# Two products put between q and the output projection on TensorE, and the PSUM banks changed round

## The chip, the cores and the metric

The kernel runs on one core of one Trainium2 chip, in one launch, with inputs and output in HBM as float32. The metric is the device time of one execution in microseconds (us). Engine names follow the profile: PE is TensorE, DVE is VectorE, ACT is ScalarE, POOL is GpSimd, SP is SyncE (which issues DMAs here).

## The reference, cut to what matters

x has the shape (4, 2048, 512), the context (4, 128, 384); there are 16 heads of 32 columns.

```python
def xattn(x, context):
    q = x @ w_q + b_q
    k = context @ w_k + b_k
    v = context @ w_v + b_v            # each split into 16 heads of 32
    weights = softmax(einsum('bqhd,bkhd->bhqk', q, k) / sqrt(32))
    return einsum('bhqk,bkhd->bqhd', weights, v).reshape(B, Lq, 512) @ w_o + b_o

def ffn(x):
    real = x @ cos(theta + theta_noise)
    imag = x @ sin(phi + phi_noise)
    return sqrt(real * real + imag * imag)

x = x + xattn(layernorm(x), ctx)
x = x + ffn(layernorm(x))
```

## The kernel before, in words

The 8192 rows of x are cut into 32 tiles of 256 rows (two halves of 128, `SUB` = 2). Each float32 product is made of three matmuls: both operands are split into a high and a low part ("hi" and "lo"), and high times high, high times low and low times high are added up in PSUM (`product3`, L862). Such a product over 512 input columns is 12 matmuls. ACT writes the high parts, DVE the low parts.

A step s works on four tiles at once: the attention and the output projection of tile s, q and the maxima of the scores of tile s+1 (`q_tile`), the first layer norm of tile s+2 (`t1`), the feed-forward part of tile s-1 (`ffn`). Steps run from -2 to 33; those from 2 to 29 are seven turns of a loop of four steps. Each engine has its own program, written out by hand, and the engines meet in semaphores alone. In a step PE does, in this order: pair scores and values of tile s (L906, L916) with the four q products of tile s+1 among and behind them (`q_group`, L922); then the first half of the output projection (`output_projection(0)`, which waits until DVE has written the last low part of the attention output, `att_ready`, L751); four maximum products (`scores_for_max`, L967: q against all keys, for the row maxima that the softmax subtracts); the second half of the output projection; two maximum products; the feed-forward product 0 (cos, first half); two maximum products; most of feed-forward product 1 (sin, first half); two small transposes of the row maxima (L1034); the rest of product 1; product 2; the transposes of tile s+2 into PSUM (`transposes(0)`, L984, which waits for `xn1_ready`); two pair scores of the next tile; product 3; the transposes of tile s (`transposes(1)`, L984, which waits for `xn2_ready`). Then the next step begins.

Behind its attention chain (L747 to L768) and the low parts of q (L783), DVE does in this order: the residual sum and the layer-norm statistics of the first half (`residual(0)`, L715, which waits for `output_projection(0)`; `row_stats`, L697), two maxima (L722), `residual(1)`, two maxima, the statistics of the second half, four maxima, the statistics of tile s+2 (`x_stats`, L709, L703), its normalisation (`normalise`, L691, part 0, which makes `xn1_ready`), the aggregate of tile s (L703), the first sum of squares (L728), the low parts of the transposed tile s+2 (L738), the normalisation of tile s (L691, part 1, which makes `xn2_ready`), the second sum of squares and the first low part of the transposed tile s (L738).

POOL does, per step: two sums that make the result of tile s-2 (L437), the inverse deviation of tile s+2 and then that of tile s (`inverse_deviation`, L430 and L432, each fed by an aggregate on DVE), and, behind these, two sums that add the bias row to x (L454). ACT takes the exponentials and logarithms, the high parts of q (L589), one load of x (L553), the squares (L529), the negated maxima (L610), the key mask (L621) and the high parts of the transposed tiles (L540).

Four PSUM banks (`gen`) are shared by all of this. Their use is fixed by the tuples in L56: q in 0 and 1, the output projection in 2 and 3, the four feed-forward products in 0, 1, 3, 2, the row maxima in 2, the transposes in 0, 1 and 0, 3. A product that takes a bank waits for the semaphore of whoever read it last: `sq_done` (ACT's squares), `x2_ready` (DVE's residual), `q_ready` (the low parts of q).

Of the kernel before, what the change touches and what calls it, by code (L numbers as in the profile page):

```python
# [32 lines left out]
SUB = T // P  # L33
# [4 lines left out]
NG = NH // HG  # L38
# [14 lines left out]
CONSTS = 5  # L53
STACK_CONSTS = 2

Q_BANK, WO_BANK, FFN_BANK, MAXT_BANK, TR1_BANK, TR2_BANK = (0, 1), (2, 3), (0, 1, 3, 2), 2, (0, 1), (0, 3)  # L56
V_BANK = (2, 3, 2, 3)
EXP_LN_SET = "natural_log_exp_and_others"
ANGLE_TILES = 2 * FT
# [6 lines left out]
FIRST = -2  # L66
# [32 lines left out]
def wait(eng, sem, tile, per, n):  # L99

    if not tile.static:
        eng.wait_ge(sem, tile.count(per, n))
    elif tile.c * per + n > 0:
        eng.wait_ge(sem, min(tile.c * per + n, NT * per))


def is_step(s, c):
    return s.static and s.c == c
# [7 lines left out]
def loaded_early(tile):  # L116

    return tile.static and 0 <= tile.c <= 2
# [14 lines left out]
def xattn_ffn(nc, x, ctx_768, w_q, b_q, w_k, b_k, w_v, b_v, w_o, b_o, theta, phi, theta_noise, phi_noise, out):  # L133
    with ExitStack() as stack:
# [6 lines left out]
        def sem(name):  # L141
            return stack.enter_context(nc.semaphore(name))
# [81 lines left out]
        wlo_ready = sem("wlo_ready")  # L224
# [10 lines left out]
        bn2_done = sem("bn2_done")  # L235
# [19 lines left out]
        maxt_mm = sem("maxt_mm")  # L255
# [11 lines left out]
        att_ready = sem("att_ready")  # L267
        wo_mm = sem("wo_mm")
        x2_ready = sem("x2_ready")
        tr2_mm = sem("tr2_mm")  # L270
        xt2_hi = sem("xt2_hi")
        xt2_ready = sem("xt2_ready")
        ffn_mm = sem("ffn_mm")
        sq_done = sem("sq_done")
# [10 lines left out]
        def smax_bank(i):  # L285

            bank = (scores, values_sums)[i % 4 // 2][:, i % 2]
            return bank.rearrange("p a t -> p (a t)")
# [3 lines left out]
        def angle_source(c):  # L292

            f = c % FT
            return (theta, theta_noise, wcos, f) if c < FT else (phi, phi_noise, wsin, f)
# [352 lines left out]
        def _(dve):  # L648
# [18 lines left out]
            def trig_rest(c):  # L667
                _, _, w, f = angle_source(c)
                dve.wait_ge(trig_hi, c + 1)
                dve.tensor_tensor(w[:, 1, f], angle_in[c][:, 0], w[:, 0, f].bitcast(F32),  # L670
                                  ALU.subtract).then_inc(trig_lo, 1)

            def values_in(b):
                dve.wait_ge(v_mm, b + 1)
                dve.tensor_tensor(v_sb[:, b], gen[:, V_BANK[b], :], bv_row, ALU.add).then_inc(v_ready, 1)
# [7 lines left out]
            def step(s):  # L683
                q_tile, t1, ffn = s + 1, s + 2, s + -1
# [10 lines left out]
                def row_stats(tile, part, w, ready, done):  # L695
                    wait(dve, ready, tile, SUB, w + 1)
                    dve.bn_stats(stats[:, SUB * part + w], xres[:, tile.batch, w]).then_inc(done, 1)  # L697

                def aggregate(tile, part, done, ready):
                    wait(dve, done, tile, SUB, SUB)  # L700
                    dve.sem_inc(passed, 1)
                    for w in range(SUB):
                        last = dve.bn_aggr(meanvar[:, SUB * part + w], stats[:, SUB * part + w])  # L703
                    last.then_inc(ready, 1)

                def x_stats():
                    dve.wait_ge(x_loaded[t1.batch], 16 * (t1.chunk + 1))
                    for w in range(SUB):
                        dve.bn_stats(stats[:, w], xres[:, t1.batch, w]).then_inc(bn_done, 1)  # L709
                    aggregate(t1, 0, bn_done, stats1_ready)  # L710

                def residual(w):

                    wait(dve, wo_mm, s, SUB, w + 1)
                    dve.tensor_tensor(xres[:, s.batch, w], gen[:, WO_BANK[w], :], xres[:, s.batch, w],  # L715
                                      ALU.add).then_inc(x2_ready, 1)

                def maxima(some):
                    for i in some:
                        w, g = i // NG, i % NG  # L720
                        wait(dve, smax_mm, q_tile, SUB * NG, i + 1)
                        dve.tensor_reduce(rowmax[:, w].rearrange("p (j g) -> p g j", g=NG)[:, g],  # L722
                                          smax_bank(i).rearrange("p (j k) -> p j k", j=HG),
                                          AX.X, ALU.max).then_inc(max_ready, 1)
# [61 lines left out]
                        last.then_inc(q_ready, 1)  # L786
                if is_step(t1, 2):
                    x_stats()
                if s.exists:
                    wait(dve, xb_ready, s, 1, 1)  # L790
                    residual(0)
                    row_stats(s, 1, 0, x2_ready, bn2_done)
                if q_tile.exists:
                    wait(dve, maxt_mm, s, 1, 1)
                    if is_step(s, FIRST + 1):
                        values_in(1)
                    maxima(range(2))
                if s.exists:
                    residual(1)
                if q_tile.exists:  # L800
                    maxima(range(2, 4))
                    if is_step(s, FIRST + 1):
                        trig_rest(3)
                        x_stats()
                        values_in(2)
                if s.exists:
                    row_stats(s, 1, 1, x2_ready, bn2_done)
                if q_tile.exists:
                    maxima(range(4, SUB * NG))
                    if is_step(s, FIRST + 1):  # L810
                        trig_rest(4)
                        values_in(3)
                if t1.exists and (is_step(t1, 0) or not loaded_early(t1)):
                    x_stats()
                if is_step(s, 0):
# [39 lines left out]
                if is_step(s, FIRST + 1):  # L855
                    reduce_angle(5)

            steps(dve, step)

        @block.tensor  # L860
        def _(pe):
# [34 lines left out]
            def step(s):  # L896
                q_tile, t1, ffn = s + 1, s + 2, s + -1
# [72 lines left out]
                def feed_forward(u, k_tiles=range(FT)):  # L970
                    w, weights = u // 2, wsin if u % 2 else wcos
                    if is_step(ffn, 0) and u < 2:
                        pe.wait_ge(trig_lo, FT * (u + 1))
                    last = product3(gen[:, FFN_BANK[u], :], lambda a, f: xt2[:, a, f, P * w:P * (w + 1)],
                                    lambda b, f: weights[:, b, f], k_tiles)
                    if FT - 1 in k_tiles:
                        last.then_inc(ffn_mm, 1)
# [9 lines left out]
                def output_projection(w):  # L987

                    product3(gen[:, WO_BANK[w], :], lambda a, f: att_t[:, a, f, P * w:P * (w + 1)],
                             lambda b, f: wo[:, b, f]).then_inc(wo_mm, 1)  # L990

                if ffn.exists and not q_tile.exists:
                    wait(pe, xt2_ready, ffn, 2, 2)
                    wait(pe, sq_done, s + -2, 2 * SUB, 2 * SUB)
                    feed_forward(0)
                    feed_forward(1)
                if s.exists:
                    if is_step(s, 0):  # L1000
                        pe.wait_ge(wlo_ready, 2)
                    wait(pe, att_ready, s, NG, NG)
                    wait(pe, sq_done, s + -2, 2 * SUB, 2 * SUB)
                    wait(pe, xt2_ready, ffn, 2, 2)
                    output_projection(0)
                if q_tile.exists:
                    wait(pe, kmask_ready, q_tile, 1, 1)
                    wait(pe, q_hi, q_tile, 2, 2)
# [1 line left out]
                    wait(pe, exp_done, s, PAIRS, PAIRS)  # L1010
                    scores_for_max(range(4))
                if s.exists:
                    output_projection(1)
                if is_step(s, FIRST + 1):
                    v_product(2)
                if q_tile.exists:
                    scores_for_max(range(4, 6))
                    wait(pe, q_ready, q_tile, 2, 2)
                if ffn.exists and q_tile.exists:
                    wait(pe, xt2_ready, ffn, 2, 2)  # L1020
                    feed_forward(0)
                if q_tile.exists:
                    scores_for_max(range(6, SUB * NG))
                if is_step(s, FIRST + 1):
# [4 lines left out]

                if q_tile.exists:  # L1030
                    wait(pe, max_ready, q_tile, SUB * NG, SUB * NG)
                    wait(pe, x2_ready, s, SUB, 1)
                    for w in range(SUB):
                        last = pe.transpose(gen[0:NH, MAXT_BANK, P * w:P * (w + 1)], rowmax[:, w], ident[:])  # L1034
                    last.then_inc(maxt_mm, 1)
                if ffn.exists and q_tile.exists:
                    feed_forward(1, range(FT - 1, FT))
                if ffn.exists:
                    wait(pe, x2_ready, s, SUB, SUB)
                    feed_forward(2)  # L1040
                if is_step(s, FIRST):
                    pe.wait_ge(ktlo_ready, 2)
                if t1.exists:
                    wait(pe, xn1_ready, t1, 1, 1)
                    wait(pe, sq_done, ffn, 2 * SUB, 2)
                    transposes(0, TR1_BANK, tr1_mm)
                if q_tile.exists and starts_early(q_tile):
# [1 line left out]
                    pair_scores(q_tile, 1)  # L1049
                if ffn.exists:  # L1050
                    wait(pe, negmax_ready, q_tile, 1, 1)
                    wait(pe, sq_done, s + -2, 2 * SUB, 2 * SUB)
                    feed_forward(3)
                if s.exists:
                    wait(pe, xn2_ready, s, 1, 1)
# [31 lines left out]
```

## Time and profile before

| | |
|---|---|
| device time, median of 3 runs | 1190.66 us (1188.81 to 1191.61) |
| span of the profiled execution | 1184.3 us, 21609 instructions |
| PE busy | 1105.9 us (93%) |
| DVE busy | 828.1 us (70%) |
| ACT busy | 646.2 us (55%) |
| POOL busy | 285.8 us (24%) |
| mean granted TensorE clock | 0.976 of full speed |

The span runs from the first to the last instruction of one execution, which the profiler recorded; the page gives no device time of that execution beside its span. Idle time of an engine is put down to the event that ended it. A busy PE is not PE at its peak, since the ends of matmuls are modelled: a matmul row overlaps the next by about 0.16 us. The rows on which the prediction rests stand in a section of their own below.

### The profile page before, as it was taken

How to read it: one execution, taken by the hardware profiler on the slowest of the kernel's cores; microseconds unless marked ns; L12 is line 12 of the kernel's file. 1: busy time of each engine (PE TensorE's matmuls, PEld its weight loads, DVE VectorE, ACT ScalarE, POOL GpSimd, SP SyncE). 2: the span in 40 equal slices, each digit the busy share in tenths (PEclk: the TensorE clock that was granted, in tenths of full speed). 3: DMA queues.
4: the chain of work that ended last, by engine and by line, in shares of the span. 5: the costliest groups of instructions: out<-in, count | busy, mean ns of one | idle time of the engine just before them, and what ended most of it. 6: DMA issues, size and time to landing. Idle time of an engine off the chain costs nothing.

```text
span 1184.3 us, 21609 instructions
## 1 busy us (share of the span) xinstructions
PE 1105.9 (93%) x7292; PEld 858.9 (73%) x7292; DVE 828.1 (70%) x1714; ACT 646.2 (55%) x1178; POOL 285.8 (24%) x304
## 2 busy tenths in 40 slices
PE   4787999998999899999999989999999999999997
PEld 2465777776777777776777767777677767777775
DVE  6896767775776767675777767777677757777753
ACT  4365555555655455664555566555466635556642
POOL 6492122211212212221221222122022212112211
PEclk8888999999999999999999999999999999999999
DMA  6941233331133333123333312333321233332210
GB/s 223 244 104 29 52 90 90 90 91 55 51 77 90 92 91 87 57 55 74 90 90 90 89 36 59 91 90 91 91 71 54 57 92 90 90 89 73 57 51 38
DMA packets 35568, 98.26 MB, mean 83 GB/s; under 512 B 9344, under 2 KB 10368, under 8 KB 35072
## 3 DMA queue, kind: packets, MB, share of 16 engines
q1 hardware_dynamic: 30992, 80.51, 25.5%
q10 hardware_dynamic: 4464, 16.25, 4.9%
q8 instruction: 70, 1.15, 0.4%
q14 instruction: 42, 0.34, 0.1%
HBM read 25.96 MB, written 16.78 MB: 36 GB/s over the span
## 4 chain that ended last, share of the span: by engine, by line
PE 76%; DVE 15%; issue 3%; ACT 3%; DMA 2%; POOL 1%; SPq 0%; POOLq 0%; ACTq 0%; DVEq 0%
PE gen L866 51%; PE values_sums L916 9%; PE scores L906 6%; DVE att_t L751 5%; PE gen L984 5%; PE scores L967 2%; PE values_sums L967 2%; DVE att L760 2%; DVE att_t L747 2%; DVE rden L764 2%; DVE att L768 1%; ACT rden L521 1%; ACT rden L516 1%; DMA xres<-in_x_dram 1%; DMA kstack<-att_t 1%
## 5 line engine op out<-in xcount | busy, mean ns | idle before, releaser
L529 ACT ACTIVATE squares<-gen 128x512 f32<-128x512 f32 x128 | 76.5, 599 | 342.6 <-PE gen L866 339.2
L866 PE MATMUL gen<-wo,att_t 128*128 128x512 f32 x768 | 192.6, 399 | 18.9 <-DVE att_t L751 18.9
L866 PEld LDWEIGHTS gen<-xt,wq 128*128 128x128 f32 x1536 | 185.4, 189 | 27.5 <-issue 27.5
L866 PE MATMUL gen<-xt,wq 128*128 128x256 f32 x1536 | 198.8, 285 | 0.0
L866 PE MATMUL gen<-wsin,xt 128*128 128x512 f32 x768 | 196.4, 399 | 0.0
L866 PE MATMUL gen<-wcos,xt 128*128 128x512 f32 x768 | 189.9, 396 | 2.5 <-DVE xt L738 1.7
L437 POOL TENSOR_TENSOR xres<-xres,squares 128x512 f32<-128x512 f32 x62 | 83.8, 1373 | 415.0 <-ACT squares L578 415.0
L866 PEld LDWEIGHTS gen<-wo,att_t 128*128 128x128 f32 x768 | 141.9, 188 | 56.9 <-DVE att_t L751 16.4
L866 PEld LDWEIGHTS gen<-wcos,xt 128*128 128x128 f32 x768 | 144.0, 188 | 38.2 <-DVE xt L738 2.0
L866 PEld LDWEIGHTS gen<-wsin,xt 128*128 128x128 f32 x768 | 140.1, 188 | 30.1
L511 ACT ACTIVATE probs<-scores 128x512 f32<-128x512 f32 x256 | 139.0, 599 | 35.4 <-PE scores L906 35.1
L430 POOL TENSOR_TENSOR vareps<-meanvar,eps 128x2 f32<-128x2 f32 x64 | 21.8, 340 | 441.4 <-DVE meanvar L703 441.4
L760 DVE TENSOR_TENSOR att<-values_sums,rden 128x256 f32<-128x256 f32 x128 | 53.9, 421 | 105.0 <-ACT rden L521 103.6
L738 DVE TENSOR_TENSOR xt<-gen,xt 128x512 fp32r<-128x512 f32 x128 | 84.8, 684 | 50.8 <-ACT xt L540 50.6
L906 PE MATMUL scores<-qstack,kstack 97*128 97x256 f32 x512 | 95.2, 310 | 17.9 <-issue 15.8
L906 PEld LDWEIGHTS scores<-qstack,kstack 97*128 97x128 f32 x512 | 73.2, 200 | 35.5 <-issue 21.4
L691 DVE TENSOR_SCALAR xn<-xres,meanvar,rstd 128x512 f32<-128x512 f32 x128 | 71.5, 599 | 32.6 <-POOL rstd L432 32.6
L715 DVE TENSOR_TENSOR xres<-gen,xres 128x512 f32<-128x512 f32 x64 | 44.3, 691 | 71.4 <-PE gen L866 71.3
L751 DVE TENSOR_TENSOR att_t<-att,att_t 128x256 fp32r<-128x256 f32 x128 | 88.1, 688 | 1.1
L916 PE MATMUL values_sums<-probs,v_sb 128*32 128x256 f32 x1024 | 85.3, 406 | 1.8 <-DVE att L768 1.3
L621 ACT ACTIVATE kmask<-kstack 32x512 fp32r<-32x512 f32 x128 | 80.2, 626 | 6.0 <-DMA kstack<-att_t 4.9
L916 PE MATMUL values_sums<-probs,ones 128*32 128x256 f32 x1024 | 82.1, 393 | 0.0
(107 smaller groups left out, 1478.1 us busy)
## 6 DMA issues: line engine op xcount, KB each, us to landing
qstack<-qt SPq DMA_DIRECT2D x384, 128.0 KB, 4.4
xres<-in_x_dram ACTq DMA_DIRECT2D x31, 512.0 KB, 4.7
out_dram<-xres SPq DMA_DIRECT2D x31, 512.0 KB, 2.8
kstack<-att_t SPq DMA_DIRECT2D x8, 256.0 KB, 8.2
probs<-in_L_xattn_w_q_dram SPq DMA_DIRECT2D x1, 1024.0 KB, 5.5
probs<-in_L_xattn_w_o_dram SPq DMA_DIRECT2D x1, 1024.0 KB, 5.2
kstack<-xt SPq DMA_DIRECT2D x4, 256.0 KB, 9.9
probs<-in_ctx_dram SPq DMA_DIRECT2D x1, 768.0 KB, 4.6
```

The source lines that it names most:

```text
L437: pool.tensor_tensor(xres[:, done.batch, w], xres[:, done.batch, w], sq_real[:, w], ALU.add).then_inc(result_ready, 1)
L511: act.activation(probs[:, k % 4], scores[:, k % 2], ACT.Exp, scale=SCALE).then_inc(exp_done, 1)
L529: act.activation(sq_imag if u % 2 else sq_real[:, u // 2], gen[:, FFN_BANK[u], :], ACT.Square).then_inc(sq_done, 1)
L621: last = act.activation(kmask[HD * j:HD * (j + 1), :, j, :], kstack[0:HD, j, :, t1.batch, :].bitcast(F32), ACT.Copy)
L691: last = dve.tensor_scalar(xn[:, part, w], xres[:, tile.batch, w], meanvar[:, r, 0:1], rstd[:, r:r + 1], ALU.subtract, ALU.mult)
L738: dve.tensor_tensor(xt[:, 1, 2 * k:2 * k + 2].rearrange("p f t -> p (f t)"), gen[:, banks[k], :], xt[:, 0, 2 * k:2 * k + 2].rearrange("p f ...
L751: dve.tensor_tensor(att_t[:, 1, g], att[:, g % 2], att_t[:, 0, g].bitcast(F32), ALU.subtract).then_inc(att_ready, 1)
L760: dve.tensor_tensor(a, values_sums[:, g % 2, 1], r, ALU.mult).then_inc(newton_a, 1)
L866: last = pe.matmul(out_, left(a, f), right(b, f), start=(f == 0 and n == 0), stop=(f == FT - 1 and n == 2))
L906: last = pe.matmul(scores[:, k % 2, i], kstack[0:KROWS, j0 + i, g, tile.batch], qstack[0:KROWS, j0 + i, g], start=True, stop=True)
L916: last = pe.matmul(values_sums[HD * j:HD * (j + 1), g % 2, part], ones[:] if part else v_sb[:, s.batch, HD * h:HD * (h + 1)], probs[:, (2 ...
L984: last = pe.transpose(gen[:, banks[k], at:at + P], xn[:, part, w, P * f:P * (f + 1)], ident[:])
```

## The change

On PE, feed-forward product 0 now stands right behind the q products, and the first four maximum products behind it, ahead of the first half of the output projection; the second half of the output projection takes the place where product 0 stood, behind maximum products 4 and 5. On DVE, the first four maxima come first, then the residual sum and the statistics of the first half, then the other four maxima, then the residual sum and the statistics of the second half. The output projection moves to banks 3 and 0, the feed-forward products to 2, 1, 3 and 2, and the waits follow the banks. No instruction of an engine is added or taken away except waits.

```diff
-Q_BANK, WO_BANK, FFN_BANK, MAXT_BANK, TR1_BANK, TR2_BANK = (0, 1), (2, 3), (0, 1, 3, 2), 2, (0, 1), (0, 3)
+Q_BANK, WO_BANK, FFN_BANK, MAXT_BANK, TR1_BANK, TR2_BANK = (0, 1), (3, 0), (2, 1, 3, 2), 2, (0, 1), (0, 3)
 # DVE
-                if s.exists:
-                    wait(dve, xb_ready, s, 1, 1)
-                    residual(0)
-                    row_stats(s, 1, 0, x2_ready, bn2_done)
                 if q_tile.exists:
                     wait(dve, maxt_mm, s, 1, 1)
 ...
-                    maxima(range(2))
-                if s.exists:
-                    residual(1)
-                if q_tile.exists:
-                    maxima(range(2, 4))
+                    maxima(range(4))
 ...
                 if s.exists:
-                    row_stats(s, 1, 1, x2_ready, bn2_done)
+                    wait(dve, xb_ready, s, 1, 1)
+                    residual(0)
+                    row_stats(s, 1, 0, x2_ready, bn2_done)
                 if q_tile.exists:
                     maxima(range(4, SUB * NG))
 ...
+                if s.exists:
+                    residual(1)
+                    row_stats(s, 1, 1, x2_ready, bn2_done)
                 if t1.exists and (is_step(t1, 0) or not loaded_early(t1)):
                     x_stats()
 # PE
-                if ffn.exists and not q_tile.exists:
+                if ffn.exists:
                     wait(pe, xt2_ready, ffn, 2, 2)
                     wait(pe, sq_done, s + -2, 2 * SUB, 2 * SUB)
                     feed_forward(0)
+                if ffn.exists and not q_tile.exists:
                     feed_forward(1)
-                if s.exists:
-                    if is_step(s, 0):
-                        pe.wait_ge(wlo_ready, 2)
-                    wait(pe, att_ready, s, NG, NG)
-                    wait(pe, sq_done, s + -2, 2 * SUB, 2 * SUB)
-                    wait(pe, xt2_ready, ffn, 2, 2)
-                    output_projection(0)
 ...
                     scores_for_max(range(4))
                 if s.exists:
-                    output_projection(1)
+                    if is_step(s, 0):
+                        pe.wait_ge(wlo_ready, 2)
+                    wait(pe, att_ready, s, NG, NG)
+                    output_projection(0)
 ...
                     scores_for_max(range(4, 6))
                     wait(pe, q_ready, q_tile, 2, 2)
-                if ffn.exists and q_tile.exists:
-                    wait(pe, xt2_ready, ffn, 2, 2)
-                    feed_forward(0)
+                if s.exists:
+                    output_projection(1)
 ...
                     wait(pe, max_ready, q_tile, SUB * NG, SUB * NG)
-                    wait(pe, x2_ready, s, SUB, 1)
+                    wait(pe, sq_done, ffn, 2 * SUB, 1)
 ...
                 if ffn.exists:
-                    wait(pe, x2_ready, s, SUB, SUB)
+                    wait(pe, x2_ready, s, SUB, 1)
                     feed_forward(2)
 ...
                     wait(pe, xn1_ready, t1, 1, 1)
+                    wait(pe, x2_ready, s, SUB, SUB)
                     wait(pe, sq_done, ffn, 2 * SUB, 2)
                     transposes(0, TR1_BANK, tr1_mm)
 ...
                     wait(pe, negmax_ready, q_tile, 1, 1)
-                    wait(pe, sq_done, s + -2, 2 * SUB, 2 * SUB)
+                    wait(pe, sq_done, ffn, 2 * SUB, 1)
                     feed_forward(3)
```

## Rows read from the trace of the kernel before

**Rows 1.** The chain that ended last, shares of the span by engine.

```profile
PE 76%; DVE 15%; issue 3%; ACT 3%; DMA 2%; POOL 1%; SPq 0%; POOLq 0%; ACTq 0%; DVEq 0%
```

**Rows 2.** Waits of PE: waited for, us in total, times, longest us.

```profile
PE gen L866 <- DVE att_t L751: 18.9, 30, 1.9
...
PE gen L984 <- DVE xn L691: 5.3, 3, 2.3
```

**Rows 3.** Timeline of PE in one step: start us, us, operation [idle before <-releaser].

```profile
529.51 3.07 PE L866 MATMUL gen<-wo,att_t 128*128 128x512 f32 x12 [0.55 <-DVE att_t L751]
532.42 0.63 PE L967 MATMUL scores<-kmask,qt 128*128 128x512 f32 x2
...
533.35 2.96 PE L866 MATMUL gen<-wo,att_t 128*128 128x512 f32 x12
536.15 0.62 PE L967 MATMUL scores<-kmask,qt 128*128 128x512 f32 x2
...
539.41 0.62 PE L967 MATMUL values_sums<-kmask,qt 128*128 128x512 f32 x2
...
545.69 1.04 PE L984 MATMUL gen<-ident,xn 128*128 128x128 f32 x8
...
549.85 1.09 PE L984 MATMUL gen<-ident,xn 128*128 128x128 f32 x8
```

**Rows 4.** Timeline of DVE in the same step.

```profile
527.91 1.55 DVE L751 TENSOR_TENSOR att_t<-att,att_t 128x256 fp32r<-128x256 f32 x1
...
532.69 0.69 DVE L715 TENSOR_TENSOR xres<-gen,xres 128x512 f32<-128x512 f32 x1 [1.03 <-PE gen L866]
533.42 0.69 DVE L697 BATCH_NORM_STATS2 stats<-xres 128x6 f32<-128x512 f32 x1
...
536.35 0.69 DVE L715 TENSOR_TENSOR xres<-gen,xres 128x512 f32<-128x512 f32 x1 [1.05 <-PE gen L866]
536.96 1.28 DVE L722 TENSOR_REDUCE rowmax<-values_sums 128x4 f32<-128x512 f32 x2
...
541.13 1.27 DVE L709 BATCH_NORM_STATS2 stats<-xres 128x6 f32<-128x512 f32 x2
...
543.91 1.00 DVE L691 TENSOR_SCALAR xn<-xres,meanvar,rstd 128x512 f32<-128x512 f32 x2 [1.09 <-POOL rstd L432]
...
548.48 1.24 DVE L691 TENSOR_SCALAR xn<-xres,meanvar,rstd 128x512 f32<-128x512 f32 x2
```

**Rows 5.** Timeline of POOL in the same step.

```profile
527.89 2.72 POOL L437 TENSOR_TENSOR xres<-xres,squares 128x512 f32<-128x512 f32 x2 [12.63 <-ACT squares L578]
...
546.43 2.55 POOL L454 TENSOR_TENSOR xres<-xres,bo_row 128x512 f32<-128x512 f32 x2
```

**Rows 6.** Timeline of ACT in the same step.

```profile
529.13 1.57 ACT L589 ACTIVATE qt<-gen,bq_col 128x256 fp32r<-128x256 f32 x4
```

**Rows 7.** Timeline of all engines around the end of the step before.

```profile
512.70 2.56 POOL L454 TENSOR_TENSOR xres<-xres,bo_row 128x512 f32<-128x512 f32 x2
...
513.32 1.29 DVE L738 TENSOR_TENSOR xt<-gen,xt 128x512 fp32r<-128x512 f32 x2 [1.40 <-ACT xt L540]
...
514.52 1.49 DVE L691 TENSOR_SCALAR xn<-xres,meanvar,rstd 128x512 f32<-128x512 f32 x2
...
516.14 1.09 PE L984 MATMUL gen<-ident,xn 128*128 128x128 f32 x8
...
516.88 0.60 ACT L540 ACTIVATE xt<-gen 128x512 fp32r<-128x512 f32 x1 [0.21 <-PE gen L984]
```

**Rows 8.** Timeline of DVE in step 0 and of PE in step 31.

```profile
88.87 0.69 DVE L715 TENSOR_TENSOR xres<-gen,xres 128x512 f32<-128x512 f32 x1 [1.05 <-PE gen L866]
...
1158.87 3.08 PE L866 MATMUL gen<-wcos,xt 128*128 128x512 f32 x12 [0.78 <-DVE xres L715]
```

**Rows 9.** Stretches behind two loop turns: busy time by engine, granted clock, DMA share, GB/s.

```profile
692.84:701.00 8.16, 8.14 (x93) 5.36 (x94) 4.22 (x12) 6.39 (x15) 0.00 (x0) 1.00 0.02 5
830.85:839.00 8.15, 8.13 (x76) 4.98 (x80) 3.46 (x9) 5.29 (x12) 0.00 (x0) 0.79 0.02 5
```

More of the change, by code:

```diff
@@ L788, in step @@
                     x_stats()
+                if q_tile.exists:
+                    wait(dve, maxt_mm, s, 1, 1)
+                    if is_step(s, FIRST + 1):
+                        values_in(1)
+                    maxima(range(4))
+                    if is_step(s, FIRST + 1):
+                        trig_rest(3)
+                        x_stats()
+                        values_in(2)
                 if s.exists:
@@ L793, in step @@
                 if q_tile.exists:
-                    wait(dve, maxt_mm, s, 1, 1)
-                    if is_step(s, FIRST + 1):
-                        values_in(1)
-                    maxima(range(2))
-                if s.exists:
-                    residual(1)
-                if q_tile.exists:
-                    maxima(range(2, 4))
[L802 to L805, printed above, removed]
-                if s.exists:
-                    row_stats(s, 1, 1, x2_ready, bn2_done)
-                if q_tile.exists:
                     maxima(range(4, SUB * NG))
```

## The prediction

> **What bounds the kernel now.** I read the chain that ended last first: PE carries 76% of it and DVE 15% [rows 1]. So the kernel is bound by the stream of PE and by what holds that stream up. The waits of PE come second: in the steady steps there is one that returns, on the last low part of the attention output, 18.9 us in 30 waits, the longest 1.9 (the reader is to see how few the others are: the transposes waited for xn only 3 times) [rows 2]. Third, the timelines of one step show what stands around that wait, and how close behind PE the other chains run [rows 3 to 6].
>
> **What the change takes away.** The number of matmuls stays; only the order moves. Ahead of the output projection PE now has feed-forward product 0 and four maximum products: 2.80 us (one product, from 533.35 to 536.15) and 0.93 (from 532.42 to 533.35) [rows 3]. That is 3.7 us of cover against a wait of 0.55, so it goes whole. Without the 1.9 of step 0, which I count below, the wait is (18.9 - 1.9) / 29 = 0.59 on average [rows 2]. Two things go with it: a matmul that does not wait starts 0.16 before the modelled end of the one before (529.51 + 3.07 = 532.58 against 532.42), and the product behind the wait takes 2.91 us where the next takes 2.80 [rows 3]. Together 0.59 + 0.16 + 0.11 = **0.86 us per step**.
>
> Do the moved products wait themselves? Product 0 needs the second low part of the transposed tile, which DVE writes in the middle of the attention chain. The maximum products need the high parts of q, which ACT has at 529.13 + 1.57 = 530.70 [rows 6]; PE would come to them at 529.51 - 0.70 + 2.80 = 531.6. Both cost nothing; the cover is 0.9 us. DVE begins its maxima as they arrive and is through with the first four (two take 1.28 [rows 4]) about 2.5 us later, at 534.1, before the first half of the projection ends at about 535.5; so the statistics of that half are not held up, and maxima 4 and 5 are read before PE sends 6 and 7. The row-maximum transposes now wait for the square of product 0, which has from 531.6 to 541.2 to be made. No DMA is moved; the queues of SP and POOL get the same list. I take zero for all of these, with bounds of 0 and the 0.9 above for the q parts.
>
> **What it adds on DVE, first stall.** Before, the residual sum of the second half and its statistics came between the maxima. Now both stand behind the last maximum, and the statistics of tile s+2 stand behind them. So count from the start of maximum products 6 and 7 on PE (539.41 in these rows). PE reaches the transposes of tile s+2 6.28 us later (545.69) [rows 3], before and after the change alike, since the same instructions lie between. DVE now needs, from the same instant: the first of the two products, 0.62 less one product's 0.23 (0.93 / 4) [rows 3], and 0.04 for the signal (a projection half ends at 533.35 + 2.96 = 536.31, the residual starts at 536.35): 0.43. Two maxima at a pitch of 0.60 each, 1.19. The residual sum and the wait for its own result, 0.73 (532.69 to 533.42). The statistics, 0.59 (two take 1.27, one 0.68) [rows 4]. From x_stats to the end of the normalisation 541.13 to 544.91, 3.78 [rows 4], POOL's part included. Sum 6.72; with 0.1 for the signal to PE (0.13 in the step before: 514.52 + 1.49 = 516.01 against 516.14 [rows 7]) 6.82. **PE waits 0.54 where before it had 0.78 to spare** (544.91 against 545.69), and transposes behind a wait take 1.09 for 1.04 [rows 3, 7]: 0.59 per step. Bounds: 0.45 without a signal, 0.65 with one more 0.1 in DVE's chain.
>
> **Second stall.** The normalisation of tile s hangs on the first one through POOL. POOL's two bias sums start 1.52 us behind the end of the first normalisation (544.91 to 546.43) [rows 4, 5]. The second normalisation ends 0.74 us behind POOL's last sum here (548.48 + 1.24 = 549.72 against 546.43 + 2.55 = 548.98 [rows 4, 5]) and 0.75 behind it in the step before (516.01 against 515.26 [rows 7]), though it had lain beside POOL for 0.50 us in the one and for 0.74 in the other. So beside POOL's sum it makes no progress at all. The coupling is there before the change: in that step the second transposes could start only 0.13 behind this end. Now, from the end of the first normalisation: the transposes start at 0.1, ACT's first high part 0.74 later (516.14 to 516.88) and lasts 0.60, two low parts take 1.20 (513.32 to 514.52) [rows 7]; the second normalisation is asked for at 0.1 + 0.74 + 0.60 + 0.02 + 1.20 = 2.66. POOL's first sum ends at 1.52 + 1.28 = 2.80, so the request falls into the first of the two sums, where before it fell into the second. What happens then is in the trace: the last low part of the attention output is asked for at 527.91, 0.02 behind the start of POOL's result sums, and ends at 529.46, which is 0.29 behind the end of POOL's first (527.89 + 1.28 = 529.17), and POOL's pair takes 2.72 instead of 2.55 [rows 4, 5]. DVE gets in between the two. So the first half of the normalisation ends at 2.80 + 0.29 = 3.09, POOL's pair at 1.52 + 2.72 = 4.24, and the second half, which waits for it, at 4.53; PE can start at 4.63. PE comes there 4.16 us behind the start of the first transposes (545.69 to 549.85 [rows 3]), 4.21 with their slower run: at 4.31. **Second stall 0.32, and 0.05 for the transposes: 0.37 per step**; bounds 0 (both halves get in) and 0.65 (neither).
>
> The Trainium skill's page "SBUF — State Buffer", section "Who interferes with whom", says that VectorE and GpSimd share one pair of ports, that whoever issues first holds it for the whole instruction, and that the other blocks fully. The rows above agree with it (0.74 and 0.75 whatever the overlap); by the two normalisation rows alone the second stall would be 0.65, by the rule held instruction by instruction it is 0.37, which is the value that I carry.
>
> **The sum.** Per step -0.86 + 0.59 + 0.37 = +0.10. Steps 2 to 29 have all parts: 28 x 0.10 = +2.8 us. Step 30 has no tile s+2, hence no first stall and no bias sums: -0.86. In step 31 feed-forward product 2 now waits for the first half's residual alone: 0.78 of waiting, 0.16 and 0.11 as above [rows 8], -1.05. In step 0 DVE is the one that PE waits for, and it no longer idles 1.05 before the second residual [rows 8]: -1.05. Together 2.8 - 0.9 - 1.0 - 1.0 = -0.1 us on a span of 1184.3. The record has no device time of that execution; the median of the runs, 1190.66, is 6.4 above the span, and I carry these 6.4 over: **1190.5 us, no change**. (A difference below 0.2%, 2.4 us, can't be told from none here.) The gain does not vanish because the wait was cheap; it is given back at two later places.
>
> **Rivals.** (1) The second normalisation comes too late for the gap between POOL's sums. It decides at 0.14 us: if it is asked for later than 2.80 behind the first, both halves run behind the whole pair, as in every step before. Then the second stall is 0.65, a step +0.38, and the whole 28 x 0.38 - 2.9 = +7.7: 1198.4 us, slower. For it: 0.14 is little. Against: every term of the 2.66 is from a row. (2) The second stall does not appear, because both halves get through before POOL's second sum, or POOL starts later: 28 x (-0.27) - 2.9 = -10.5, 1180.2 us. For it: one instruction gets in in each step; against: POOL's second sum is by then itself waiting. (3) The first stall does not appear, because the chain from the last maximum to the transposes is shorter than I think: 28 x (-0.86) - 2.9 = -27, 1163.7 us. Against it stand 6.72 us of rows against 6.28. That the wait on the attention output stays is no rival: 3.7 us of cover against 1.9 at most.
>
> Beside these the loop's turns scatter. Behind one turn the granted clock was 1.00 of full speed (2.4 GHz) over 8.2 us, behind another 0.79, part of it at 1.2 GHz [rows 9]: 0.21 x 8.15 = 1.7 us for each of the six jumps back. One or two of them falling otherwise are 2 to 3 us, as wide as the spread of the runs before.
>
> **Chances.** The forecast 0.50, rival 1 0.23, rival 2 0.14, rival 3 0.08, another loss (a stall at the turns, a later low part of q) 0.05. The forecast's own range is 1187 to 1195: within 0.2% 0.31, faster 0.10, slower 0.09. Rival 1 gives 0.22 slower and 0.01 same, rivals 2 and 3 0.21 faster and 0.01 same, the last 0.03 slower, 0.02 same. In all faster 0.31, same 0.35, slower 0.34. The range that leaves out rival 3 and the far end of rival 1 is 1177 to 1201.
>
> **What would show it.** The wait on L751 gone from PE's list. In its place a wait of the transposes for xn in nearly every step, some 0.5 us for tile s+2 and 0.2 to 0.4 for tile s. POOL's bias pair at 2.7 us instead of 2.55 if the normalisation gets in between; 2.55, with the normalisation ending 0.74 behind it, says rival 1. No xn wait before the second transposes says rival 2, none at all rival 3. The forecast is wrong if PE's waits for xn sum to under 10 us or over 35.

## The result, and the profile after

The changed kernel took 1201.32 us in the median of 4 runs (1197.18 to 1208.04), the kernel before 1190.37; the ratio is 1.0099, 95% interval 1.0063 to 1.0135. Eight more runs of it, set against 25 of the kernel before, gave 1197.30 and 1.0061 (1.0038 to 1.0083). It is slower by 7 to 11 us; 1190.5 was forecast, with a range from 1177 to 1201.

The chain of waits of the changed kernel, shares by engine, has less of PE and more of DVE, POOL and "issue" than before [rows 1]:

```profile
PE 64%; DVE 18%; issue 7%; POOL 6%; ACT 3%; DMA 2%; SPq 1%; DVEq 0%; POOLq 0%; ACTq 0%
```

In its waits of PE (columns as in [rows 2]) the wait on `att_t` is gone. The transposes wait for xn 61 times where it was 3:

```profile
PE gen L981 <- DVE xn L691: 27.0, 61, 4.3
```

One step of the changed kernel, all engines (to be read beside [rows 3 to 5]). Product 0 starts with no idle time behind the q products, and both stalls stand where the prediction put them:

```profile
502.52 2.97 PE L863 MATMUL gen<-wcos,xt 128*128 128x512 f32 x12
...
505.33 0.63 PE L964 MATMUL scores<-kmask,qt 128*128 128x512 f32 x2
...
512.32 0.63 PE L964 MATMUL values_sums<-kmask,qt 128*128 128x512 f32 x2
512.76 1.29 DVE L722 TENSOR_REDUCE rowmax<-values_sums 128x4 f32<-128x512 f32 x2 [0.82 <-PE values_sums L964]
...
513.96 0.68 DVE L715 TENSOR_TENSOR xres<-gen,xres 128x512 f32<-128x512 f32 x1
514.68 0.69 DVE L697 BATCH_NORM_STATS2 stats<-xres 128x6 f32<-128x512 f32 x1
...
515.29 1.27 DVE L709 BATCH_NORM_STATS2 stats<-xres 128x6 f32<-128x512 f32 x2
...
518.05 1.01 DVE L691 TENSOR_SCALAR xn<-xres,meanvar,rstd 128x512 f32<-128x512 f32 x2 [1.09 <-POOL rstd L432]
...
519.12 1.09 PE L981 MATMUL gen<-ident,xn 128*128 128x128 f32 x8 [0.34 <-DVE xn L691]
...
519.81 1.08 ACT L540 ACTIVATE xt<-gen 128x512 fp32r<-128x512 f32 x2
...
520.58 2.75 POOL L454 TENSOR_TENSOR xres<-xres,bo_row 128x512 f32<-128x512 f32 x2
...
521.65 1.97 DVE L691 TENSOR_SCALAR xn<-xres,meanvar,rstd 128x512 f32<-128x512 f32 x2
...
523.75 1.09 PE L981 MATMUL gen<-ident,xn 128*128 128x128 f32 x8 [0.25 <-DVE xn L691]
```

From the maximum products (512.32) to the end of the first normalisation (519.06) it takes 6.74 us; 6.72 was forecast. The second normalisation is asked for 2.59 behind that (forecast 2.66), inside POOL's first bias sum; it then takes 1.97 us where it took 1.24 [rows 4], and POOL's pair takes 2.75 where it took 2.55 [rows 5]: DVE got in between the two sums. It ends 4.56 behind the first (forecast 4.53).

In the first step behind a jump of the loop it goes otherwise. PE starts 0.23 behind the first normalisation (451.00), not 0.06; the second is asked for 2.75 behind it instead of 2.59 and misses the gap, by little: POOL's first sum ended about 0.05 later (452.52 + 1.28 = 453.80, half of the pair). POOL's pair keeps its 2.56, and the normalisation ends 0.73 behind the pair:

```profile
449.99 1.01 DVE L691 TENSOR_SCALAR xn<-xres,meanvar,rstd 128x512 f32<-128x512 f32 x2 [1.09 <-POOL rstd L432]
...
451.23 1.09 PE L981 MATMUL gen<-ident,xn 128*128 128x128 f32 x8 [0.51 <-DVE xn L691]
...
452.52 2.56 POOL L454 TENSOR_TENSOR xres<-xres,bo_row 128x512 f32<-128x512 f32 x2
...
453.75 2.06 DVE L691 TENSOR_SCALAR xn<-xres,meanvar,rstd 128x512 f32<-128x512 f32 x2
...
455.94 1.09 PE L981 MATMUL gen<-ident,xn 128*128 128x128 f32 x8 [0.34 <-DVE xn L691]
```

Over the 12 us behind a jump back, the granted clock of the kernel before was 0.86 at five jumps and 1.00 at one; in the changed kernel it was 0.86 at five and 0.72 at one, and in its second profile (e13, below) 0.86 at four, 0.76 and 0.72. At each of these jumps PE had been idle for 2.5 to 3.0 us. Two of the six stretches of the changed kernel (columns as in [rows 9], the clock is the third number from the end):

```profile
279.15:291.15 12.00, 11.98 (x113) 8.32 (x114) 6.57 (x19) 8.81 (x17) 0.00 (x0) 0.86 0.02 4
419.61:431.61 12.00, 11.98 (x100) 7.65 (x101) 5.08 (x15) 7.33 (x16) 0.00 (x0) 0.72 0.01 3
```

### The profile page after: what moved, and what is told of

Its sections match the earlier page's. It is cut to its first block, busy times and chain, and to the rows that moved or that the text cites. A ratio compares the mean times of both kernels' runs of the same rounds, so it can differ in the third digit from the quotient of the medians.

```text
span 1195.4 us, 21592 instructions
## 1 busy us (share of the span) xinstructions
PE 1115.1 (93%) x7292; PEld 857.7 (72%) x7292; DVE 855.6 (72%) x1714; ACT 650.9 (54%) x1178; POOL 290.6 (24%) x304
## 4 chain that ended last, share of the span: by engine, by line
PE 64%; DVE 18%; issue 7%; POOL 6%; ACT 3%; DMA 2%; SPq 1%; DVEq 0%; POOLq 0%; ACTq 0%
PE gen L863 39%; PE values_sums L913 11%; DVE xn L691 6%; PE scores L903 5%; PE gen L981 5%; DVE xt L738 3%; DVE stats L709 3%; PE scores L964 2%; DVE rowmax L722 2%; PE values_sums L964 2%; POOL rstd L432 2%; ACT xt L540 2%; DVE xres L715 1%; DMA kstack<-att_t 1%; DMA squares<-in_L_ffn_phi_noise_dram 1%
## 5 line engine op out<-in xcount | busy, mean ns | idle before, releaser
L863 PEld LDWEIGHTS gen<-xt,wq 128*128 128x128 f32 x1536 | 185.0, 188 | 26.7 <-issue 26.7
L863 PE MATMUL gen<-wo,att_t 128*128 128x512 f32 x768 | 189.5, 395 | 0.0
L610 ACT ACTIVATE negmax<-gen 16x256 fp32r<-16x256 f32 x32 | 12.0, 374 | 215.3 <-PE gen L1027 215.3
L691 DVE TENSOR_SCALAR xn<-xres,meanvar,rstd 128x512 f32<-128x512 f32 x128 | 92.9, 768 | 32.5 <-POOL rstd L432 32.5
L903 PE MATMUL scores<-qstack,kstack 97*128 97x256 f32 x512 | 96.7, 314 | 18.1 <-issue 16.6
L722 DVE TENSOR_REDUCE rowmax<-values_sums 128x4 f32<-128x512 f32 x128 | 82.3, 685 | 25.3 <-PE values_sums L964 25.3
L981 PE MATMUL gen<-ident,xn 128*128 128x128 f32 x512 | 72.2, 286 | 27.0 <-DVE xn L691 27.0
L981 PEld LDWEIGHTS gen<-ident,xn 128*128 128x128 f32 x512 | 57.2, 145 | 53.7 <-issue 26.8
L722 DVE TENSOR_REDUCE rowmax<-scores 128x4 f32<-128x512 f32 x128 | 82.0, 683 | 12.6 <-PE scores L964 12.6
```

The lines of the kernel that those rows point to most:

```text
L691: last = dve.tensor_scalar(xn[:, part, w], xres[:, tile.batch, w], meanvar[:, r, 0:1], rstd[:, r:r + 1], ALU.subtract, ALU.mult)
L863: last = pe.matmul(out_, left(a, f), right(b, f), start=(f == 0 and n == 0), stop=(f == FT - 1 and n == 2))
L903: last = pe.matmul(scores[:, k % 2, i], kstack[0:KROWS, j0 + i, g, tile.batch], qstack[0:KROWS, j0 + i, g], start=True, stop=True)
L981: last = pe.transpose(gen[:, banks[k], at:at + P], xn[:, part, w, P * f:P * (f + 1)], ident[:])
```

## The experiments

The theory A: the 0.8 us per step that the change takes from PE's wait is given back at two waits for xn, the first made by DVE's new order, the second by POOL's bias sums, which hold up the normalisation. The rival B: the loss sits in the start, in the clock and at the jumps, and DVE's order has no part. More rivals are named in the expectations.

The table has all kernels. A step is counted in its profile from the start of the second transposes to that of the next: inside a turn (the usual value), and over a jump back (mean). "To the clock" is the mean over the runs of time x (1 - mean granted clock), which each run records: an estimate of what the lower clock cost, if PE is the bound throughout. The kernel before ran beside each of them; its own mean there was 26.7 to 29.7 us, and its median 1188.4 to 1190.4. The ratios are against these runs; the first row has those beside e10 to e13.

| kernel | median us | ratio to before (95%) | step | over a jump | to the clock |
|---|---|---|---|---|---|
| before | 1190.1 (25 runs) | | 33.72 | 38.04 | 29.7 |
| changed | 1201.3 | 1.0099 (1.0063 to 1.0135) | 33.90 | 38.90 | 37.6 |
| e13 changed, again | 1197.3 | 1.0061 (1.0038 to 1.0083) | 33.90 | 39.21 | 32.8 |
| e1 statistics first | 1165.6 | 0.9808 (0.9773 to 0.9843) | 32.94 | 37.48 | 28.3 |
| e2 bias sums later | 1175.8 | 0.9888 (0.9864 to 0.9911) | 33.42 | 37.79 | 25.0 |
| e3 both | 1158.1 | 0.9753 (0.9720 to 0.9786) | 32.87 | 36.52 | 24.9 |
| e4 before, bias sums later | 1181.9 | 0.9937 (0.9918 to 0.9957) | 33.65 | 37.42 | 24.8 |
| e6 bias sums in halves | 1188.1 | 0.9975 (0.9957 to 0.9992) | 33.46 | 39.42 | 37.1 |
| e7 DVE's order alone | 1226.1 | 1.0310 (1.0269 to 1.0350) | 34.69 | 40.77 | 34.3 |
| e8 before, long turns | 1174.1 | 0.9866 (0.9849 to 0.9882) | 33.72 | 38.29 | 23.5 |
| e9 changed, long turns | 1175.8 | 0.9870 (0.9853 to 0.9888) | 33.90 | 38.77 | 21.2 |
| e10 both, long turns | 1143.0 | 0.9600 (0.9571 to 0.9628) | 32.88 | 36.48 | 22.2 |
| e11 last step of a turn | 1187.1 | 0.9968 (0.9952 to 0.9984) | 33.90, 32.95 | 38.41 | 28.3 |
| e12 second step of a turn | 1187.5 | 0.9981 (0.9963 to 0.9999) | 33.90, 32.94 | 38.86 | 29.1 |
| e14 before, no loop | 1162.6 | 0.9763 (0.9734 to 0.9792) | 33.62 | | 19.8 |
| e15 changed, no loop | 1166.5 | 0.9798 (0.9772 to 0.9824) | 33.87 | | 20.1 |
| e16 both, no loop | 1133.6 | 0.9527 (0.9501 to 0.9553) | 32.80 | | 17.7 |

**e1, the statistics of tile s+2 ahead of the second residual** (they then fill DVE's wait for POOL's inverse deviation):

```diff
-                if s.exists:
-                    residual(1)
-                    row_stats(s, 1, 1, x2_ready, bn2_done)
                 if t1.exists and (is_step(t1, 0) or not loaded_early(t1)):
                     x_stats()
+                if s.exists:
+                    residual(1)
+                    row_stats(s, 1, 1, x2_ready, bn2_done)
```

> The changed kernel with one edit on VectorE: the statistics of tile s+2 stand ahead of the second residual sum and its statistics, not behind them. Theory A (the change's gain of 0.81 us per step is given back at two stalls that VectorE's new order makes): the normalisation of tile s+2 comes 1.1 us earlier, the wait of the first transposes goes, the second transposes wait 0.1 to 0.2 us, as now and then before; steps of 33.0 us instead of 33.9, about 1169 us. Rival B (the loss sits in the start and in the clock behind the loop's turns, and the order of VectorE does not matter): within 5 us of the changed kernel's 1201. Rival C (the changed banks slow the products): 1201 less the first stall only where products get no shorter; product time 2.80 would be seen to be longer.

It took 1165.6 us, steps of 32.94 (two took 33.88 and 33.46). In its timeline the residual lies in the 1.09 us in which DVE otherwise waits for POOL, the first normalisation ends at 439.81, 0.77 before PE takes it, and neither transposes wait:

```profile
435.92 1.27 DVE L709 BATCH_NORM_STATS2 stats<-xres 128x6 f32<-128x512 f32 x2
437.35 0.25 DVE L703 BATCH_NORM_AGGREGATE meanvar<-stats 128x2 f32<-128x6 f32 x2 [0.16 <-DVE stats L709]
437.51 0.66 DVE L715 TENSOR_TENSOR xres<-gen,xres 128x512 f32<-128x512 f32 x1
...
438.82 0.99 DVE L691 TENSOR_SCALAR xn<-xres,meanvar,rstd 128x512 f32<-128x512 f32 x2
...
440.58 1.04 PE L981 MATMUL gen<-ident,xn 128*128 128x128 f32 x8
...
444.75 1.09 PE L981 MATMUL gen<-ident,xn 128*128 128x128 f32 x8
```

The products keep their length: from the wcos product to the next start in the changed kernel it is 505.33 - 502.52 = 2.81 us, against 2.80 for a product before, so the banks cost nothing that shows (rival C falls). Rival B falls for the steps.

**e2, the bias sums one step later, and e3, both edits:**

```diff
+                biased = s + 1
+                if biased.exists:
+                    if is_step(biased, 0):
+                        pool.wait_ge(rows_loaded, 32)
+                    wait(pool, xn1_ready, biased, 1, 1)
+                    for w in range(SUB):
+                        last = pool.tensor_tensor(xres[:, biased.batch, w], xres[:, biased.batch, w], bo_row[:], ALU.add)
+                    last.then_inc(xb_ready, 1)
                 if is_step(s, FIRST):
                     add_noise(0)
 ...
-                    wait(pool, xn1_ready, new, 1, 1)
-                    for w in range(SUB):
-                        last = pool.tensor_tensor(xres[:, new.batch, w], xres[:, new.batch, w], bo_row[:], ALU.add)
-                    last.then_inc(xb_ready, 1)
```

> The changed kernel with one edit on GpSimd: the two bias sums of tile s+2 are made one step later, behind the result sums, where VectorE has no instruction that they hold up. Theory A: the second normalisation takes 1.0 us instead of 2.0, the wait of the second transposes (0.25 idle, 0.46 with its edges) goes, the first stays; steps of 33.45 us, about 1187 us. Rival B: no change from 1201. A rival to the port as cause (the second transposes wait for the inverse deviation or for ScalarE's copies): the wait stays, 1201.

> Both edits on the changed kernel: the statistics of tile s+2 ahead of the second residual, and the bias sums one step later. Theory A: neither wait on xn, none on the attention output, steps of 32.9 us, 1163 to 1167 us, faster than both kernels. Rival B: near 1201.

In e2 the first transposes still wait (0.34 us in the usual step; the rows are from the first step behind a jump, where it is 0.50 as in the changed kernel), the second normalisation takes 1.00 us, and the second transposes start without a wait:

```profile
437.88 1.09 PE L984 MATMUL gen<-ident,xn 128*128 128x128 f32 x8 [0.50 <-DVE xn L694]
...
440.40 1.00 DVE L694 TENSOR_SCALAR xn<-xres,meanvar,rstd 128x512 f32<-128x512 f32 x2
...
442.08 1.03 PE L984 MATMUL gen<-ident,xn 128*128 128x128 f32 x8
```

The step is 33.42 (33.45 expected), e3's 32.87 (32.9 expected), 0.85 below the kernel before. So the second stall is worth 33.90 - 33.42 = 0.48, the first 33.42 - 32.87 = 0.55. The medians lie 5 to 11 us below what I expected for e2 and e3; that part goes with less time lost to the clock (25.0 and 24.9 us lost to it, the changed kernel 32.8 to 37.6).

**e7, DVE's new order in the kernel before:** the diff of the change for DVE, nothing else.

> The kernel before with the change's order of VectorE alone (maxima ahead of the first residual, both residuals' statistics behind the maxima); TensorE and the banks as before. Theory A: the wait on the attention output stays (0.55 idle), both new waits on xn come beside it (0.34 and 0.25 idle): 1.0 us per step more, about 1218 us. Rival B: 1190, since TensorE's order is as before. If the stalls come from TensorE's order and not from VectorE's: 1190 too.

Its waits of PE have the old wait and the new ones side by side (the row on "issue" is idle time at the jumps, 16.6 us in the changed kernel), and the step is 34.69, 0.97 more (1.0 expected):

```profile
PE gen L981 <- DVE xn L691: 26.2, 61, 4.2
PE scores L903 <- issue: 21.6, 7, 4.6
PE gen L863 <- DVE att_t L751: 17.0, 29, 0.7
```

So the new waits come from DVE's order and not from PE's. The median is 8 us above what I expected; a step over a jump grew by 2.73 us, not by 0.97.

**e4, the bias sums later in the kernel before, and e6, each bias sum of the changed kernel in two halves:**

```diff
                     for w in range(SUB):
-                        last = pool.tensor_tensor(xres[:, new.batch, w], xres[:, new.batch, w], bo_row[:], ALU.add)
+                        for h in (slice(0, D // 2), slice(D // 2, D)):
+                            last = pool.tensor_tensor(xres[:, new.batch, w, h], xres[:, new.batch, w, h], bo_row[:, h], ALU.add)
```

> The kernel before with the bias sums on GpSimd one step later, and nothing else. Theory A: there the second transposes do not wait, so taking GpSimd's sums away from the normalisation gains nothing in a step (33.72 us as before), at most 0.2 in the odd step that waited; 1186 to 1190 us against some 1188. Rival (the bias sums cost in every step, whatever VectorE's order): 0.4 us per step less, about 1177 us, as in the changed kernel.

> The changed kernel with each of GpSimd's two bias sums cut into two of half the columns, at the same place. If the block lasts as long as one GpSimd instruction (theory A), VectorE gets in at each quarter: the second normalisation ends about 3.9 us behind the first instead of 4.56, the wait of the second transposes goes, steps of 33.45 us, 1176 to 1185. If VectorE is slowed for as long as GpSimd works at all, the cut changes nothing or adds the cost of two more instructions: 33.9 to 34.2 us per step, 1201 to 1208.

In e6 POOL works longer (3.20 us), yet the second normalisation takes 1.54 and the second transposes do not wait:

```profile
483.35 3.20 POOL L455 TENSOR_TENSOR xres<-xres,bo_row 128x256 f32<-128x256 f32 x4
...
484.42 1.54 DVE L693 TENSOR_SCALAR xn<-xres,meanvar,rstd 128x512 f32<-128x512 f32 x2
...
486.11 1.07 PE L983 MATMUL gen<-ident,xn 128*128 128x128 f32 x8
```

The block ends with the POOL instruction, not with POOL's work: 33.46 us per step, as expected, though the median (1188.1) is above the 1176 to 1185 expected, with 37.1 us lost to the clock. In e4 the step is 33.65, near the 33.72 of theory A and far from the rival's 33.3: in the kernel before the bias sums cost 0.07 us per step. Its median lies 8.5 us below before, most of it over the jumps and in the clock. As a time it is between the two expectations and decides nothing.

**e8 to e10, eight steps in a turn (two jumps for six); e11 and e12, the edit of e1 in one step of each turn; e13, the changed kernel again.** The body of `steps` goes over `2 * NB` steps and 3 turns; in e11 and e12 the edit holds where `s.c % NB` is 1 or 3.

> The kernel before with eight steps in a turn of the loop instead of four, so that there are two jumps back, not six. A jump costs 4.3 us there (38.0 against 33.72), so 17 us less: about 1171 us. If the instructions' loading binds elsewhere in the longer body, less.

> The changed kernel with eight steps in a turn. Theory A with the turns as part of the loss (a jump costs 5.0 us there, 0.7 more than before, since the stalls ahead of it lengthen the stretch at half clock): 20 us less, about 1181 us, and 8 to 9 us above the kernel before with the same long turns. If the turns have no part in the loss: 11 us or more above it.

> Both edits (statistics first, bias sums a step later) on the changed kernel and eight steps in a turn: 1158 less four jumps of 3.6 us, 1141 to 1146 us, the fastest of all.

> The changed kernel with the statistics of tile s+2 ahead of the second residual (the edit that takes the waits on xn away) in the last step of each turn of the loop alone, the one in front of the jump back: 7 of 28 steps. Theory A with the turns (the stalls in front of a jump make the stretch behind it dearer, 2.3 us per jump): 7 x 0.96 = 6.7 us from the steps and 5 to 14 from the six jumps, 1181 to 1189 us, and clearly under the kernel with the same edit in the second step of a turn. If a jump costs what it costs whatever lies ahead of it: 1194, like that one.

> The same edit in the second step of each turn alone, far from the jump: 7 x 0.96 = 6.7 us from the steps, nothing from the jumps, about 1194 us by either theory; below 1189 would say that the place in the turn has no part.

> The changed kernel itself, on the chip of the two runs before, so that these are set against it and not against a run elsewhere: 1197 to 1203 us, steps of 33.90, jumps at 5 us in the profile.

With long turns the two kernels are 1.7 us apart, well under the 8 to 9 expected: the loss seems to shrink with the number of jumps (in that pair the changed kernel also loses 2.3 us less to the clock). But e11 and e12 gave the same time, both 10 us under e13 on the same chip, where 6.7 us lie in the steps: whether a stall stands in front of a jump or far from it makes no difference that shows. My idea of why a jump is dearer in the changed kernel fell.

**e14 to e16, no loop at all:** all steps written out.

> The kernel before with all steps written out, so that no engine jumps back. Six jumps at 4.3 us fall away: 1162 to 1166 us. If loading the longer program costs as much as the jumps, no gain.

> The changed kernel with all steps written out. If the remainder of the loss sits at the jumps: 2 to 5 us above the kernel before in the same form (28 steps of 0.19 us more, 1 us in step 1, 2.8 us less in steps 0, 30 and 31). If it sits in the steps: 7 to 11 us above it.

> Both edits (statistics first, bias sums a step later) on the changed kernel, all steps written out: 1158 less six jumps of 3.6 us, 1135 to 1139 us, 28 us below the kernel before in the same form (28 x 0.85 and 2.8 at the ends, 1 in step 1).

Without jumps the changed kernel is 3.9 us above the kernel before, inside the 2 to 5 expected, and both lose the same to the clock (20.1 and 19.8). By these medians some 4 us of the loss are in the steps and the ends, and the rest, 3 to 7 us, is what six jumps cost more: (1197.3 to 1201.3 - 1166.5) / 6 = 5.1 to 5.8 each, against (1190.3 - 1162.6) / 6 = 4.6. But this pair alone does not settle the split. In the profile of e14 two steps take 1.5 and 1.9 us more than the usual 33.62, because a tile of x came late and DVE waited for its load, which no step from 2 to 29 of e15 shows:

```profile
836.85 1.29 DVE L704 BATCH_NORM_STATS2 stats<-xres 128x6 f32<-128x512 f32 x2 [1.65 <-DMA xres<-in_x_dram]
...
906.05 1.28 DVE L704 BATCH_NORM_STATS2 stats<-xres 128x6 f32<-128x512 f32 x2 [2.04 <-DMA xres<-in_x_dram]
```

Whether the other runs of e14 have such steps is not known; without them the difference would be near 7 us. A second count does without e14: step by step, the two profiles of the changed kernel (the first one and e13) against that of the kernel before, all with the loop. Behind step 0 the steps that cross no jump, with the ends, cost 4.3 and 2.9 us more, the six steps over a jump 5.1 and 7.0. Of these, 1.1 is the usual 0.18 per step and some 1.6 the longer stalls in the first step behind a jump; 2.4 and 4.3 us are left for the jumps themselves and the clock behind them. The start, up to step 0, is left out: it scatters by 5 us over all profiles. The counts agree within their scatter, and so does the time lost to the clock over all runs, 32.8 and 37.6 us against 29.7. With both edits 28.9 us come out below the kernel before in the same form (28 expected), and e16 beats both kernels: 1133.6 us, 0.9527 of the kernel before (0.9501 to 0.9553).

## Why the prediction was wrong

- *What the change takes away, 0.86 per step.* Right, or a little too much. The wait on `att_t` is gone, and e3, where nothing is given back, has steps 0.85 shorter (33.72 - 32.87). Of these, 0.07 is what moving the bias sums wins in the kernel before (e4), which leaves 0.78 for the removed wait.
- *First stall, 0.59.* Right: 0.34 of idle time, 0.16 for the lost overlap and 0.05 for the transposes make 0.55, and 0.72 in the first step behind a jump. e2 and e3 differ by 0.55. The chain from the maxima was 6.74 us for 6.72.
- *Second stall, 0.37.* The mechanism was right to the instruction, the term too small: 0.25 + 0.16 + 0.05 = 0.46 in the usual step (0.48 by e2). POOL's pair was 0.03 longer than I had added up, the signal to PE 0.03, and the first transposes, from which PE's way is counted, started 0.06 behind the normalisation and not 0.10. It is 0.34 + 0.16 + 0.05 = 0.55 in the seven first steps behind a jump or at the loop's entry, where the outcome is rival 1's, though its condition was not quite met: the request came 2.75 behind the first normalisation, and I had put the limit at 2.80. I had asked which of the two it would be; it was both, by the step's place in the turn.
- *The sum of the steps.* +0.10 was forecast. Inside a turn it is +0.18, and between the usual steps without a loop +0.25. Over 28 steps +0.18 makes 5.0 us where +2.8 was forecast.
- *Steps 0, 30 and 31.* Counted from transposes to transposes, steps 30 and 31 gained 0.76 and 1.06 in the first profile and as much in e13, near the forecast (0.86, 1.05). For step 0 the gain is not shown: 0.96 in the first profile, but a loss of 0.24 in e13 and of 1.14 from e14 to e15.
- *"Steps 2 to 29 have all parts."* This left out step 1, which has no wait to lose but both stalls: 36.81 us for 34.51 in the first profiles, 35.36 in e13, so 0.8 to 2.3 us. (The 2.5 us by which step -1's transposes came later there are no part of the change: over all profiles they start between 60.2 and 63.7 us, whatever the kernel.)
- *The jumps, taken as scatter to both sides.* This is the step that failed most. The prediction put the difference that the jumps make at nothing; six of them cost 3 to 7 us more in the changed kernel, part of it the longer stalls of the first step, the rest at the jumps and in a lower clock behind them. Why the clock falls further there stays open: e11 and e12 speak against the stalls right in front of a jump as the reason.
- *No change, as the likeliest.* The steps and ends alone came to 3 to 4 us in the loop profiles and 3.9 by e14 and e15, 0.3%, where -0.1 was forecast. Slower, which I gave 0.34, was the outcome. That it came out near rival 1's 1198.4 us is luck: rival 1's second stall showed in 7 of 28 steps, and the jumps made up the rest.

## What to carry to other kernels

When a wait is taken from the bound engine, follow the feeding engine's list down to the next thing that the bound engine takes from it, and count its slack before the edit: here 0.78 us of slack stood against 1.3 us put in front of it. Work moved on one engine can be paid through a third one: look for what starts behind the moved instruction on an engine that shares something with it. The better order puts the new work where that engine waits anyway (e1) and moves the blocker to a place where nobody needs it (e2). And look at the loop too: writing the steps out won the kernel before 27.7 us (e14), nearly as much as the change with both repairs won inside the loop (30.3 us, e3).

## What the runs showed of the hardware

- A DVE normalisation of a tile in SBUF made no progress beside a POOL sum of two SBUF tiles, and got in at the end of that POOL instruction, before the next one in POOL's queue: 1.00 us alone (e2), 1.24 in the kernel before, where it asked during the second sum, 1.97 when it had asked during the first of two sums, 1.54 against four half sums. When it asked only 0.05 us before the end of the first sum it was not let in, and took 2.06. The low parts, which read PSUM and one SBUF tile, kept their 1.29 us beside the same sums.
- A jump back of the loop costs 4.3 us over a step in the profile of the kernel before, 5.0 and 5.3 in the two of the changed kernel (part of it the longer stalls of the first step) and 3.6 in e3's. The granted clock over the 12 us behind it was 1.00 in 10 of 20 jumps of the loop kernels with the bias sums later (e2, e3, e4, e10) and in 4 of 52 of the others, a grouping made after the fact. I have no explanation that was tested.
- Written out in full, the program of 32 tiles lost nothing to loading its instructions that shows: no step from 2 to 29 of e15 or e16 is longer than the usual one by over 0.02 us. The two long ones of e14, 35.1 and 35.5, waited for a load of x.
